# Two scratch rows of a token laid side by side; a last stage that loads 4 KB per partition at once and shares its multiplies between VectorE and ScalarE

### What does this kernel compute?

```python
def _L1_ffn_ref(x, Wr, W1s, b1s, W2s, b2s, W1p, b1p, W2p, b2p):
    gelu = lambda t: jax.nn.gelu(t, approximate=False)
    shared = gelu(x @ W1s + b1s) @ W2s + b2s
    rw = jax.nn.softmax(x @ Wr, axis=-1)
    topw, topi = jax.lax.top_k(rw, K)                     # K = 2 of E = 8
    topw = topw / jnp.sum(topw, axis=-1, keepdims=True)
    mask = jnp.sum(jax.nn.one_hot(topi, E, dtype=topw.dtype) * topw[..., None], axis=-2)
    h = gelu(jnp.einsum('bsd,edf->bsef', x, W1p) + b1p)
    priv = jnp.einsum('bsef,efd->bsed', h, W2p) + b2p
    routed = jnp.einsum('bsed,bse->bsd', priv, mask)
    return shared + routed
...
x = x + _L1_ffn_ref(_layernorm(x, axis=-1), ...)
```

### What does the change do?

The scratch row of a token becomes 2*(p*128 + b) + k, where k is 0 for the first choice and 1 for the second. So the two rows of a token are neighbours, and so are the tokens of a partition. The last stage loads a group in one transfer, in which a partition reads 4 KB that lie together, and has 8 buffers in place of 4. ScalarE multiplies the second choice by its weight in place, four instructions of 128 columns; VectorE does the weighted add of the first choice as before and then one plain add of 512 columns. ScalarE also still issues the stores; in its loop the store of the group before stands ahead of the multiplies of a group. Elsewhere, two more instructions run once to make the row numbers, and one small instruction per block changes its kind.

```diff
-                link(nc.vector.tensor_copy(slot[:, :, 2], ids_sb[:, 0:B]))
+                link(nc.vector.tensor_scalar(slot_f, cst("ones"), cst("pidx"), float(2 * B), ALU.mult, ALU.mult))
+                link(nc.vector.scalar_tensor_tensor(slot_f, cst("iota")[:, 0:B], 2.0, slot_f, ALU.mult, ALU.add))
+                link(nc.vector.tensor_copy(slot[:, :, 2], slot_f))
...
-                    nc.vector.scalar_tensor_tensor(second[u], second[u], float(TOKENS), spare_by[u],
-                                                   ALU.mult, ALU.add).then_inc(shifted.sem, 1)
+                    nc.vector.tensor_tensor(second[u], second[u], spare_by[u], ALU.add).then_inc(shifted.sem, 1)
...
-        RING = 4
-        ys = [take(2, NB, D) for _ in range(RING)]
+        RING = 8
+        pairs = [take(NB, 2, D) for _ in range(RING)]
...
+            scaled = steps("z_scaled", RING)
...
-                        for k in range(2):
-                            sp.dma_start(ys[u][:, k], outs_dram[0:2 * TOKENS, :].rearrange(
-                                "(k b p) d -> k p b d", k=2, p=P)[k, :, bass.ds(n * NB, NB), :])\
-                                .then_inc(loaded[u], 16)
+                        sp.dma_start(pairs[u], outs_dram[0:2 * TOKENS, :].rearrange(
+                            "(p b k) d -> p b k d", p=P, k=2)[:, bass.ds(n * NB, NB), :, :]).then_inc(loaded[u], 16)
+
+            @block.scalar
+            def _(act):
+                scaled.open(act)
+
+                def store(n):
+                    act.wait_ge(x_ready.sem, x_ready.done(n))
+                    part = bass.ds(n * (NB * D), NB * D)
+                    act.dma_start(out[:, part], X[:, part]).then_inc(s_out, 16)
+
+                def scale(q, u):
+                    n = q * RING + u
+                    act.wait_ge(loaded[u], q * 16 + 16)
+                    for b in range(NB):
+                        ins = nc.scalar.activation(pairs[u][:, b, 1, :], pairs[u][:, b, 1, :], ACT.Identity,
+                                                   scale=pairw[:, 1, bass.ds(n * NB + b, 1)])
+                    ins.then_inc(scaled.sem, 1)
+
+                for u in range(RING):
+                    scale(0, u)
+                    if u > 0:
+                        store(u - 1)
+                with act.Fori(1, G // RING) as q:
+                    for u in range(RING):
+                        store(q * RING + (u - 1))
+                        scale(q, u)
+                store(G - 1)
+                act.wait_ge(s_out, 16 * G)
...
-                        dve.wait_ge(loaded[u], q * 32 + 32)
-                        for k, s in ((0, one_added), (1, x_ready)):
-                            for b in range(NB):
-                                x_b = X[:, bass.ds(n * (NB * D) + b * D, D)]
-                                ins = nc.vector.scalar_tensor_tensor(x_b, ys[u][:, k, b, :],
-                                                                     pairw[:, k, bass.ds(n * NB + b, 1)], x_b,
-                                                                     ALU.mult, ALU.add)
-                            ins.then_inc(s.sem, 1)
-                            if k == 0:
-                                dve.wait_ge(s.sem, s.done(n))
-
-            @block.scalar
-            def _(act):
-                with act.Fori(0, G) as n:
-                    act.wait_ge(x_ready.sem, x_ready.done(n))
-                    part = bass.ds(n * (NB * D), NB * D)
-                    act.dma_start(out[:, part], X[:, part]).then_inc(s_out, 16)
-                act.wait_ge(s_out, 16 * G)
+                        dve.wait_ge(loaded[u], q * 16 + 16)
+                        for b in range(NB):
+                            x_b = X[:, bass.ds(n * (NB * D) + b * D, D)]
+                            ins = nc.vector.scalar_tensor_tensor(x_b, pairs[u][:, b, 0, :],
+                                                                 pairw[:, 0, bass.ds(n * NB + b, 1)], x_b,
+                                                                 ALU.mult, ALU.add)
+                        ins.then_inc(one_added.sem, 1)
+                        dve.wait_ge(scaled.sem, scaled.done(n))
+                        dve.wait_ge(one_added.sem, one_added.done(n))
+                        x_g = X[:, cols(n)].rearrange("p (a b) -> p a b", b=D)
+                        nc.vector.tensor_tensor(x_g, x_g, pairs[u][:, :, 1, :], ALU.add).then_inc(x_ready.sem, 1)
```

### Where does the old version spend its time?

The page is one execution under the profiler, slowest core; times in us unless marked ns, Lnnn a source line. Parts: engine busy times, 40 slices in busy tenths (PEclk is TensorE's granted clock), DMA queues, the critical chain, the costliest instruction groups (busy, mean ns, idle before and its releaser), DMA issues. The chain is left out here.

```text
span 2847.5 us, 52537 instructions
## 1 busy us (share of the span) xinstructions
PE 2368.5 (83%) x13188; PEld 1954.8 (69%) x13188; DVE 2164.7 (76%) x5293; ACT 1700.3 (60%) x2826; POOL 612.7 (22%) x600
## 2 busy tenths in 40 slices
PE   3997986999999999789898996827777799999950
PEld 3995953888888889567797773315565577777740
DVE  7666965778788865777787889776665699999969
ACT  1551333888888734778787873403333488888840
POOL 0000000000000000000000002217777456666640
PEclk7997997999999999999999995858888899999975
DMA  3000000910000000000000001001111122222239
GB/s 138 0 0 0 0 18 21 226 28 0 0 0 0 0 30 0 0 0 0 1 0 1 0 1 38 29 13 52 50 49 50 45 79 80 78 81 81 77 89 313
DMA packets 135205, 118.83 MB, mean 42 GB/s; under 512 B 13040, under 2 KB 119664, under 8 KB 133872
## 3 DMA queue, kind: packets, MB, share of 16 engines
q1 hardware_dynamic: 113136, 73.60, 10.1%
q0 software_dynamic: 17408, 36.21, 3.8%
q10 hardware_dynamic: 4608, 8.39, 0.8%
HBM read 54.12 MB, written 64.03 MB: 41 GB/s over the span
## 5 line engine op out<-in xcount | busy, mean ns | idle before, releaser
L251 PE MATMUL bank<-t 128*128 128x512 f32 (+1 forms) x2008 | 833.3, 415 | 82.4 <-DVE t L1410 70.7
L252 PE MATMUL bank<-t 128*128 128x512 f32 (+1 forms) x2008 | 784.0, 390 | 0.0
L253 PE MATMUL bank<-t 128*128 128x512 f32 (+1 forms) x2008 | 783.1, 390 | 0.0
L251 PEld LDWEIGHTS bank<-t 128*128 128x128 f32 x2008 | 391.9, 195 | 191.8 <-issue 67.8
L253 PEld LDWEIGHTS bank<-t 128*128 128x128 f32 x2008 | 390.2, 194 | 77.2
L252 PEld LDWEIGHTS bank<-t 128*128 128x128 f32 x2008 | 392.3, 195 | 54.5
L1377 ACT ACTIVATE t<-bank,t 128x512 f32<-128x512 f32 (+1 forms) x504 | 295.3, 640 | 89.2 <-PE bank L253 66.0
L1979 POOL DMA_INDIRECT outs_scratch<-t x288 | 297.1, 1031 | 212.2 <-DMA outs_scratch<-t 103.2
L1744 POOL DMA_INDIRECT rows_scratch<-t x256 | 263.9, 1031 | 188.0 <-DVE t L1781 107.2
L2099 ACT ACTIVATE t<-bank,t 128x512 f32<-128x512 f32 x288 | 197.7, 686 | 45.0 <-PE bank L253 44.6
L1134 POOL COPY t<-t 128x24 f32 x32 | 20.4, 639 | 912.8 <-PEq L77 488.9
(11 more groups left out here) (240 smaller groups left out, 4120.9 us busy)
## 6 DMA issues: line engine op xcount, KB each, us to landing
rows_scratch<-fill SPq DMA_DIRECT2D x72, 264.0 KB, 6.1
t<-rows_scratch SPq DMA_DIRECT2D x72, 264.0 KB, 2.9
t<-outs_scratch SPq DMA_DIRECT2D x64, 256.0 KB, 4.2
X<-xT_dram SPq DMA_DIRECT2D x8, 1024.0 KB, 14.0
out_dram<-X ACTq DMA_DIRECT2D x32, 256.0 KB, 3.9
t<-ffn_dram SPq DMA_DIRECT2D x9, 512.0 KB, 3.5
outs_scratch<-t POOLq DMA_INDIRECT x288, 2.3
rows_scratch<-t POOLq DMA_INDIRECT x256, 2.3
```

The costliest lines, as they stand in the source:

```text
L251: nc.tensor.matmul(dst, w_low, x_high, start=start, stop=False)
L252: nc.tensor.matmul(dst, w_high, x_low, start=False, stop=False)
L253: return nc.tensor.matmul(dst, w_high, x_high, start=False, stop=stop)
```

### How long did it take before?

| what | value |
|---|---|
| time, median of 3 runs | 2838.77 us (2837.26 to 2842.84) |
| span of the profiled execution | 2847.5 us |
| PE busy over the span | 83% |
| DVE busy over the span | 76% |
| ACT busy over the span | 60% |
| POOL busy over the span | 22% |
| last stage, first load issued to the end of the span | 2764.72 to 2847.5 us |
| mean DMA rate over the span | 42 GB/s |
| mean DMA rate from 2790 to 2810 us | 335 GB/s |

### What was predicted before the run?

The prediction took a ScalarE-VectorE ring to bound the last stage, 2.6 us a group against 2.34. To 2838.8 us it added 8 for some 31 groups and 1 more: 2848 us, range 2837 to 2858.

### Faster or slower?

Run time stayed within half a per cent, up by 0.17%.

The changed kernel took 2845.33 us (median of 20 runs) and the kernel before 2840.7 us (median of 20 runs beside it). The ratio of the two is 1.0017, with a 95% interval from 1.0010 to 1.0024: slower by about 5 us, 3 to 7 by the interval.

What follows compares the result with a forecast made beforehand.

Steps and rivals of the forecast that it cites:

- the ring's cost a group: Last stage: ScalarE and VectorE waiting on each other take 2.6 us a group against 2.34, adding 0.27 us.
- ScalarE and VectorE form a ring with one turn per group: Last stage: store n-1 waits for VectorE's add n-1, add n for the multiplies behind that store; 2.6 us a turn.
- It holds for some 31 groups: Last stage: the mutual wait holds from the first buffers on, adding 8 us over some 31 groups.
- VectorE's own pace would be 1.98 us: Last stage, VectorE alone: multiply-adds 1.14 us, wait 0.15, add 0.69; 1.98 us a group, 11 us less in all.
- The larger, easier loads pay nothing: Last stage: 4 KB loads are easier on DMA engines, but VectorE did not wait for transfers after the first group.
- a first load of twice the size costs under 1 us: Start of the last stage: the doubled first load may cost under 1 us.
- so do the small instructions elsewhere: Outside the last stage: the small instructions cost less than 1 us.
- Rows scattered over wider strides may hold up the expert stage: Expert stage, slow-side risk: output rows may land later and hold it up; no size; slower by over 0.2% overall 0.63.
- Multiplies at well under 0.3 us, with the store's issue overlapping them: Last stage, faster case: VectorE's 1.98 us a group rules, ending about 2828 us; faster by over 0.2% overall 0.18.

### Why the prediction came out right, and where its sum was off

The forecast was a small loss: 2848 us, in a range of 2837 to 2858. The measured time was 2845.33 us, 0.17% over the kernel before. The two times lie closer than the two losses: forecast was a loss of 9 us from 2838.8, measured one of about 5 us from 2840.7, the median of more runs of the same kernel. The mechanism and the direction were right; that the sum came within 3 us is partly luck, since two of its errors had opposite signs: it took the ring's cost a group for too small (0.27 us more than before, measured 0.37) and the groups that pay it for too many (31, in fact 24).

The main cause is the order of two pieces of ScalarE's work in its loop. The store of group n-1 stands before the multiplies of group n and waits for VectorE's add of group n-1, and VectorE's add of group n waits for those multiplies. The two engines hand one turn back and forth, 2.71 us a group in 24 of the 32 groups, where VectorE alone had taken 2.34. With these two pieces exchanged, and nothing else, the turn was 1.84 us, the last stage took 66.4 us instead of 86.5, and the kernel went from 0.17% slower than before to 0.52% faster (ratio 0.9948).

Point by point:

- *ScalarE and VectorE form a ring with one turn per group.* Right, and its terms were close. Forecast was 2.6 us from 0.15 to wake ScalarE, 0.42 for the store's issue, 1.2 for four multiplies, 0.15 to wake VectorE, 0.69 for the add. One turn of the changed kernel's trace has 0.17 from the end of an add to the store (2800.90 to 2801.07), 0.38 for the store's issue, 0.16 more to the first multiply, 1.28 for the four, 0.03 from their end to the add and 0.69 for the add: 2.71 us. The gap between the store and the multiplies had been left out, and the wakes of both engines were taken too long. VectorE's is 0.03 us, and so is ScalarE's where the addresses are constants (2766.24 to 2766.27). The other 0.14 us ahead of the store in the loop are register instructions, for which the sum had no term, so that its 0.15 for waking ScalarE fitted by luck.
- *It holds for some 31 groups.* Wrong, and this is the step that made the sum too high. In the part of ScalarE's program ahead of its loop the multiplies of group n precede the store of group n-1, so that ScalarE is one group ahead and VectorE's own pace rules: 1.84 us a group. The ring holds in the 24 groups of the loop. They lose 24 x (2.71 - 2.34) = 8.9 us. The first 8 groups ended 14.9 us after the first multiply-add began, against 19.9 in the kernel before, and gave back 5.0: 4 by VectorE's shorter turn, and 1 because the kernel before waited 1.06 us for the load of its second group. The difference, 3.9 us, is within 0.2 us of the 3.7 by which the stage grew.
- *VectorE's own pace would be 1.98 us.* Its multiply-adds take 1.14 us for four of 128 columns and the plain add 0.69 us for 512, as forecast, but the turn is 1.84. Between the two it stands 0.10 us instead of 0.15 (2767.29 to 2767.39, too short for the timeline to print as idle time), and the multiply-adds of the next group start 0.61 us after the add does, before its 0.69 are over. The Trainium skill, page "Perfetto Trace Analysis", section "Optimizing Scalar/DVE Operations", says that each instruction carries an overhead and that fewer, larger ones get more done on a saturated engine. The trace goes the same way, one add of 512 columns in 0.69 us where four multiply-adds of 128 take 1.14, but it does not isolate the overhead, since the two operations differ.
- *The larger, easier loads pay nothing, a first load of twice the size costs under 1 us, and so do the small instructions elsewhere.* Right, but for one wait of 1.06 us that went. With the layout, its row numbers and the loads alone, the kernel was at 0.9993 of the kernel before (0.9984 to 1.0003), and its stage 1.1 us shorter. From the first load's issue to the first add it was 4.08 us in the changed kernel, against 3.96.
- *Rows scattered over wider strides may hold up the expert stage*, the risk that was named on the slow side, did not come: 474.2 us both before and after.
- *Multiplies at well under 0.3 us, with the store's issue overlapping them*, the way to a faster end that was named, did not come either: four multiplies took 1.28 us, and in the loop they began 0.16 us after the store's issue had ended.

The Trainium skill, page "Perfetto Trace Analysis", section "DMA Optimizations", says that making transfers larger (from 2 KB to 4 or 8, for instance) can raise throughput a good deal and is the first remedy for kernels bound by their transfers. The first half agrees with the runs, in which the same 16.78 MB of loads came in 4,608 packets instead of 33,792: in the stage's first microseconds, where empty buffers wait for their loads, the kernel before moved 269 to 313 GB/s in slices of 2 us and the changed one 392 to 415 in slices of 2.3 us. The condition in the second half was not met here: after the first groups VectorE set the pace, so the higher throughput was there and went unused until VectorE's turn had become shorter (414 GB/s from 2790 to 2820 us with the multiplies ahead of the store).

Left open, since it was not tried: whether the shorter turn of 1.84 us could also be fed from the old rows of 512 bytes. It asks for 427 GB/s (768 KB a group), and while the buffers stood empty those rows came at 269 to 313 GB/s, which makes it doubtful.

### What carries over to other kernels?

When work is moved to a second engine, look at what that engine's in-order program makes it wait for just before the work: a store of the last result, standing ahead of the next operand's preparation, ties the helper to the engine that it should run ahead of, and the gain turns into a wait on both sides (here 0.90 us for ScalarE and 0.97 us for VectorE in a turn of 2.71). Put what depends only on loads first, and what depends on the partner last. Then count for how many groups the bad order really holds: the part ahead of a loop may have another order than the loop, and comparing the two in one trace shows the effect before any experiment. Other differences come with it, though: here 0.28 of the 0.87 us between the two was not the order.

### What did the runs show of the hardware that was not expected?

**A full DMA share did not mean that the transfers set the pace.** These are windows of the last stage of four kernels; the columns are the window, its length, busy us and count of PE, PEld, DVE, ACT and POOL, the TensorE clock, the DMA engines' busy share and GB/s. The kernel before:

```profile
2790.00:2810.00 20.00, 0.00 (x0) 0.00 (x0) 18.78 (x70) 0.00 (x0) 0.00 (x0) 0.50 1.08 335
```

The changed kernel:

```profile
2780.00:2800.00 20.00, 0.00 (x0) 0.00 (x0) 12.47 (x36) 9.89 (x32) 0.00 (x0) 0.50 1.02 363
```

The changed kernel with the multiplies ahead of the store in ScalarE's loop:

```profile
2790.00:2820.00 30.00, 0.00 (x0) 0.00 (x0) 28.30 (x82) 20.43 (x64) 0.00 (x0) 0.50 1.03 414
```

The new layout and its loads, with the arithmetic of the kernel before:

```profile
2800.00:2820.00 20.00, 0.00 (x0) 0.00 (x0) 18.78 (x69) 0.00 (x0) 0.00 (x0) 0.50 1.02 336
```

The share is over 1.00 in all four, at rates from 335 to 414 GB/s. The second and fourth have the same 4 KB loads as the third, and a share as high, and yet the third got 414 GB/s out of them as soon as VectorE freed the buffers sooner. In the first and fourth the rate is what VectorE's pace asks for, 768 KB in 2.34 us, or 336 GB/s. In the third it asks for 427 and 414 came: there the transfers were about as slow as VectorE. What tells the bound is what the consumer waits for: in the fourth kernel VectorE waited for a load once, before its first group.

**Addresses from registers cost time only on the path.** With the store ahead of the multiplies in all 32 groups, a turn was 2.43 us where the addresses are constants and 2.71 us in the loop, 0.28 us more for the same stores and multiplies. The store begins 0.25 us after the multiply-adds do instead of 0.11, its issue takes 0.38 us instead of 0.35, and the multiplies follow 0.16 us after it instead of 0.05. In the loop ScalarE's queue runs instructions on registers in just these gaps, which it does not ahead of the loop (duration ns min/median/max, first and last start us, 2799 to 2806 us):

```profile
L2234 ACTq FUSED_REGOPS  x3: 46/46/46, 2800.2 to 2805.6; - x3
L2234 ACTq MOVE out_dram<-X x3: 29/29/29, 2800.3 to 2805.7; - x3
L2240 ACTq FUSED_REGOPS  x8: 46/46/69, 2800.8 to 2803.8; - x8
```

The first two lines are of the store, the third of the multiplies. With the multiplies ahead of the store, the same loop ran at the 1.84 us of constant addresses.
